# A Mamba and mixture-of-experts layer on eight cores: B's turn, the fold matrix and the first states' exponentials in another order

## The chip, the cores and the metric

One Trainium2 chip (trn2), eight cores, each running the same program on its own part of the data, with no traffic between cores. The metric is the device time of one launch in microseconds (us), that of the slowest core. The span of a core runs from its first to its last instruction; the device time lies a little above the longest span.

The engines, as the profile names them: PE (TensorE, matmuls), PEld (its weight loads), DVE (VectorE), ACT (ScalarE), POOL (GpSimd) and SP (SyncE, which here issues transfers). PSUM is the memory that TensorE writes; it has eight banks of 512 columns of float32 in 128 partitions.

## The reference, cut to what matters

Four sequences of 1,024 tokens, 128 wide. First a state-space layer (256 inner channels, 16 states, rank 64), then a layer norm, then a mixture of eight experts with two chosen per token, and a second layer norm.

```
xz = x @ W_in.T;  xr, z = split(xz)
xs = silu(conv4(xr) + conv_b)
dt_r, b_sel, c_sel = split(xs @ W_x.T, [64, 80])
dt = softplus(dt_r @ W_dt.T + b_dt);  a = -exp(A_log)
h[t] = exp(dt[t] * a) * h[t-1] + (dt[t] * xs[t]) * b_sel[t]
y[t] = h[t] @ c_sel[t] + D * xs[t]
x = layernorm(x + (y * silu(z)) @ W_out.T)
x = layernorm(x + top-2 mixture of eight experts(x))
```

## The kernel before, in words

Each core produces one half (512 tokens) of a sequence. The recurrence runs over all tokens before it, so a core takes two stretches of 512 tokens: the "warm" one, the first half of its sequence (zeros for a core that has the first half itself), and the "main" one, its own tokens. For the warm stretch only the state at its end is needed. It is computed without a scan, as a sum over tokens of dt * xs * b, each decayed to the end of the stretch by exp(a * later), where later is the sum of dt over all later tokens. For the main stretch the recurrence is scanned on VectorE, in two chunks of 256 tokens and eight pairs of states each: sixteen pairs.

The kernel has no planner. Each engine has its own instruction stream, written by hand, and the order in it is the order of issue; engines wait for each other by semaphores (`wait_ge`, `then_inc`). What follows is the part of each stream that the change touches, with line numbers of the kernel before.

TensorE (from L949). It waits for a cleared tile and runs three matmuls of 512 columns over zeros (L952 and 953; a float32 matmul stands in the trace as two passes). Then the projections of warm and main tokens (L962), the gates (L966), the warm projection to dt, B and C (L971, by L983 and 984), the turn of xs (L989), the first two of four warm steps matmuls (L996), the main projection (L977, by L1000 and 1001), which waits by L976 until VectorE has copied B's warm rows out of the same bank, the other two warm steps (L1002 and 1003), and B's turn: four small matmuls with the identity that turn B's 16 warm rows to columns, in bank 7 (L1004 to 1006). Then the main steps (L1011), which wait for VectorE's copy of the main rows (L1007), and the four later sums (L1016, 1017 for the late half of the warm tokens, L1019, 1021 for the early half). From L1218 the order of calls is `skip_in(0)` (the product with D into the bank of y, L1031), `rows_of_b(0)` (a row of B spread over partitions, L1046), `start_state(0)` and `(1)` (the sum over warm tokens, with two columns of B as weights, L1080), `turn_states(0)` (L1091), `rows_for(0)` (C's rows of pair 0 and B's of pair 1), and the start states of the next pairs.

VectorE (from L683). After the conv taps (L703, called for channels groups 0, 1 and 3) it waits for the matrices and forms two small tables from the identity: `fold`, the sum of two halves (L714), and `turn_pick` (L715). TensorE uses `fold` in the sums over pairs (L1039) and `turn_pick` in `turn_states`, which waits for both by L1087. Then it copies B's warm rows from PSUM (L723), the main rows of dt (L725) and of B and C (L726), adds two warm steps (L728), copies the turned B from bank 7 into two columns per state (L732), takes the rest of the rounding (L735), adds the second sum of steps (L738), and forms the products of dt and xs for the main chunk (L743) and the warm halves (L719). It clears the two banks of the start states (L749 and 751; the first is bank 7, which held the turned B) and multiplies the exponentials of the first two states, `BY_DVE = 2`, with the warm products (L755), four instructions by state and half. After those begins the loop of pairs: `drive_in` (L763), `scan` (L778) and `times_c` (L788).

ScalarE (from L482). After softplus of the steps (L542 and 545) it loads the table of Exp (L546). The first two states' exponentials go into two PSUM banks of half size (L586), the late half into one and the early half into the other, state by state; state 1 waits by L585 until VectorE has read state 0's half. Then come the exponentials of the states 2 to 15 (`decay_to_end`, L551), the decays of the scans (`decay`, L561), the copy of the start states (L568) and the carries (L578), in an order written out by hand:

```
for s in range(BY_DVE):
    for k, half in enumerate((LATE, EARLY)):
        act.wait_ge(later_ready, k + 1)
        act.wait_ge(*((f_dve, 2 * (s - 1) + k + 1) if s > 0 else (dt_m_ready, k + 1)))
        act.activation(warm_decay[k], later_bank[:, half], ACT.Exp, scale=a_neg[:, s:s + 1]).then_inc(e_ready, 1)
AHEAD = 4
decay_to_end(2)
decay(0)
```

GpSimd (from L339): its share of the conv (L379), the table `select` (L403), the diagonals of D (L398), a copy of half of the main steps (L386) and half of the main products (L394) after VectorE's L743, and then the products of the exponentials of states 2 to 15 with the warm products (L414), one instruction of 1,024 columns per state.

SyncE issues the loads at the start, then the crossings of steps and products between partition halves (L304 and 310), the experts' first weights (L320) and second weights (L322), each in the order of the stream.

## Time and profile before

| what | us |
|---|---|
| three runs, median (lowest to highest) | 175.87 (170.2 to 177.99) |
| profiled execution | 170.28 |
| its span, slowest core (range of the eight cores) | 168.5 (165.7 to 168.5) |
| VectorE busy, share of the span | 134.5 (80%) |
| TensorE busy, share of the span | 140.8 (84%) |
| ScalarE busy, share of the span | 98.1 (58%) |
| GpSimd busy, share of the span | 84.1 (50%) |

The rows further down come from the profile of one execution. Times in rows are us from the start of the core's span, unless marked as ns. A row of a timeline merges like instructions that follow each other: start, length from the first start to the last end, engine, line, operation, what is written from what, with shapes and count, and in brackets how long the engine was idle before it and who ended that. The granted clock of TensorE is a share of full speed: 1.00 is 2.4 GHz and 0.50 is 1.2 GHz.

### The profile page before, as it was taken

Reading aid. Unit: us, or ns where it says so; the run is one execution under the profiler, and the core shown is the slowest. Engines: PE = TensorE matmul, PEld = TensorE weight load, DVE = VectorE, ACT = ScalarE, POOL = GpSimd, SP = SyncE. Lnnn points to the kernel's source line nnn. Section 1 sums busy time; section 2 is a strip of 40 time slices with the busy share of each in tenths; the row PEclk is TensorE's granted clock in tenths of the full one; section 3 lists DMA queues with packets and bytes.
Section 4 is the critical chain, followed back from the end, with each engine's and each line's share of the span. In section 5 each row is a group of like instructions: output and inputs, shape, how many; then the busy total and the mean of one; then the engine's idle time right before and its main releaser. Section 6 shows DMA issues by size and latency. Waiting matters only on the chain.

```text
span 168.5 us, 2735 instructions; the slowest of 8 cores (165.7 to 168.5 us)
## 1 busy us (share of the span) xinstructions
PE 140.8 (84%) x970; PEld 96.5 (57%) x970; DVE 134.5 (80%) x230; ACT 98.1 (58%) x183; POOL 84.1 (50%) x66
## 2 busy tenths in 40 slices
PE   5996499965799677985979999999998888999780
PEld 2333257520353334433739778777786778999670
DVE  5079747569989999999799999999993389499932
ACT  3098615498997996185484962545541288676300
POOL 3849801759999999994033542616210330013211
PEclk9999968795558997558585999999999999999999
DMA  4600001999960000000000000000000000720101
GB/s 116 192 0 0 0 0 29 202 189 286 329 280 4 0 0 4 0 0 0 0 0 4 2 0 2 4 0 0 0 2 0 4 0 2 200 54 0 31 4 31
DMA packets 4268, 8.30 MB, mean 49 GB/s; under 512 B 589, under 2 KB 2718, under 8 KB 4126
## 3 DMA queue, kind: packets, MB, share of 16 engines
q1 hardware_dynamic: 4110, 8.08, 17.4%
q8 instruction: 8, 0.13, 0.3%
q10 hardware_dynamic: 144, 0.05, 0.1%
q14 instruction: 6, 0.05, 0.1%
HBM read 6.54 MB, written 0.27 MB: 40 GB/s over the span
## 4 chain that ended last, share of the span: by engine, by line
DVE 42%; PE 20%; issue 16%; ACT 8%; POOL 7%; DMA 4%; DVEq 1%; POOLq 0%; ACTq 0%
DVE h L778 16%; DVE AB L763 7%; POOL ef L414 6%; PE bank L953 3%; PE bank L1039 3%; DMA weight<-route_scratch 3%; DVE hc L788 2%; DVE weight L703 2%; PE AB L1180 2%; ACT ef L551 2%; DVE fold L714 2%; DVE hidden_lo L883 2%; DVE hidden_hi L886 2%; PE bank L977 2%; DVE xs_m L703 1%
## 5 line engine op out<-in xcount | busy, mean ns | idle before, releaser
L778 DVE TENSOR_TENSOR_SCAN h<-abar,carry,AB 128x256 f32<-128x256 f32 x60 | 39.9, 728 | 2.3 <-ACT carry L578 1.9
L414 POOL TENSOR_TENSOR ef<-ef,u_w 128x1024 f32<-128x1024 f32 x14 | 32.5, 2393 | 2.8 <-ACT ef L551 2.8
L1039 PE MATMUL bank<-hc,fold 128*64 128x256 f32 x128 | 21.6, 468 | 4.0 <-DVE hc L788 3.8
L788 DVE TENSOR_TENSOR hc<-h,AB 128x1024 f32<-128x1024 f32 x16 | 19.5, 1221 | 1.5 <-PE AB L1046 0.9
L763 DVE TENSOR_TENSOR AB<-u_both,AB 128x1024 f32<-128x1024 f32 x16 | 19.6, 1223 | 0.0
L561 ACT ACTIVATE abar<-dt_both,a_neg 128x1024 f32<-128x1024 f32 x15 | 16.9, 1147 | 2.3 <-DVE h L778 2.3
L1120 PE MATMUL C<-x1t_hi,w_lo 128*128 128x256 f32 x48 | 15.3, 318 | 0.7 <-DVE hidden_lo L888 0.3
L551 ACT ACTIVATE ef<-C,a_neg 128x1024 f32<-128x1024 f32 x14 | 15.7, 1128 | 0.0
L1039 PEld LDWEIGHTS bank<-hc,fold 128*64 128x64 f32 x128 | 9.5, 163 | 10.3 <-DVE hc L788 5.4
L434 POOL TENSOR_TENSOR total<-total,weighted 128x256 f32<-128x256 f32 x8 | 5.9, 737 | 16.5 <-ACT weighted L641 16.4
L664 ACT ACTIVATE hidden<-C,vec 128x256 f32<-128x256 f32 x32 | 12.6, 475 | 2.5 <-PE C L1124 2.2
L1121 PE MATMUL C<-x1t_hi,w_hi 128*128 128x256 f32 x48 | 14.1, 294 | 0.0
L1124 PE MATMUL C<-x1t_lo,w_hi 128*128 128x256 f32 x48 | 14.1, 293 | 0.0
L441 POOL TENSOR_TENSOR total<-total,weighted 128x256 f32<-128x256 f32 x5 | 3.7, 736 | 19.2 <-DVE weighted L876 19.2
L1046 PEld LDWEIGHTS AB<-bc_parts,select 64*128 64x128 f32 x32 | 5.5, 213 | 9.7 <-DVE AB L763 6.8
L419 POOL TENSOR_TENSOR rstd<-vareps,minus_half 128x2 f32<-128x2 f32 x4 | 2.8, 712 | 16.3 <-DVE vareps L806 16.3
L1120 PEld LDWEIGHTS C<-x1t_hi,w_lo 128*128 128x128 f32 x48 | 9.7, 203 | 1.4 <-DVE hidden_lo L888 0.6
L1046 PE MATMUL AB<-bc_parts,select 64*128 64x256 f32 x32 | 9.3, 368 | 1.2 <-DVE AB L763 0.8
L1121 PEld LDWEIGHTS C<-x1t_hi,w_hi 128*128 128x128 f32 x48 | 9.8, 204 | 0.0
L1124 PEld LDWEIGHTS C<-x1t_lo,w_hi 128*128 128x128 f32 x48 | 9.7, 202 | 0.0
L1080 PE MATMUL bank<-ef,b_warm 128*2 128x256 f32 x64 | 6.7, 436 | 3.2 <-POOL ef L414 2.9
L356 POOL TENSOR_TENSOR w_lo<-hidden,w_hi 128x1024 fp32r<-128x1024 f32 x4 | 9.4, 2424 | 0.0
(208 smaller groups left out, 340.6 us busy)
## 6 DMA issues: line engine op xcount, KB each, us to landing
hidden<-in_w SPq DMA_DIRECT2D x4, 512.0 KB, 7.9
w<-in_w SPq DMA_DIRECT2D x1, 2048.0 KB, 14.6
weight<-route_scratch SPq DMA_DIRECT2D x4, 256.0 KB, 5.8
dt_both<-h SPq DMA_DIRECT2D x6, 128.0 KB, 2.4
x_sb<-in_x_t SPq DMA_DIRECT2D x2, 256.0 KB, 3.8
u_both<-u_both SPq DMA_DIRECT2D x4, 128.0 KB, 5.8
mats<-in_mats SPq DMA_DIRECT2D x1, 384.0 KB, 5.5
w_in<-in_w_in SPq DMA_DIRECT2D x2, 128.0 KB, 3.8
```

The source lines that it names most:

```text
L414: pool.tensor_tensor(ef[s % EF_RING][:], ef[s % EF_RING][:], u_w[:], ALU.mult).then_inc(f_pool, 1)
L551: act.activation(ef[s % EF_RING][:], later_bank, ACT.Exp, scale=a_neg[:, s:s + 1]).then_inc(e_ready, 1)
L561: act.activation(abar_of[n], dt_both[:, :, tokens(c)], ACT.Exp, scale=a_neg[:, NS + k:NS + k + 1]).then_inc(abar_ready, 1)
L664: ins = act.activation(after, before, ACT.Gelu_apprx_tanh, bias=b1[:, 2 * pair + i:2 * pair + i + 1])
L763: dve.tensor_tensor(drive, u_both[:, :, tokens(c)], over_groups(b_rows), ALU.mult).then_inc(drive_done, 1)
L778: ins = dve.tensor_tensor_scan(h[n % RING][:, g], abar_of[n][:, g], drive[:, g], carry[c][:, k, g:g + 1], ALU.mult, ALU.add)
L788: dve.tensor_tensor(hc[n % RING][:], h[n % RING][:], over_groups(c_rows), ALU.mult).then_inc(hc_done, 1)
L1039: ins = pe.matmul(ysum_bank[q * Q:(q + 1) * Q, i * TC:(i + 1) * TC], fold[:], hc[n % RING][:, g, :], start=False, stop=(n % NP == NP - 1 a ...
L1046: pe.matmul(bank, select[RK:P, row:row + 2].rearrange("p r q -> p (r q)"), bc_parts[RK:P, tokens(c)], start=True, stop=True).then_inc(read ...
L1120: pe.matmul(bank, lhs_lo, rhs_hi, start=first, stop=False)
L1121: pe.matmul(bank, lhs_hi, rhs_hi, start=False, stop=False)
L1124: return pe.matmul(bank, lhs_hi, rhs_lo, start=False, stop=last)
```

## The change

Five edits.

TensorE runs two matmuls of zeros where it ran three.

On VectorE the tables `fold` and `turn_pick` (with their wait for the matrices) stand behind the second sum of steps (L738), so that the copy of B's warm rows is the first instruction after the conv taps.

On TensorE B's turn stands behind `rows_of_b(0)`, which itself stands behind the later sums; `skip_in(0)` stands behind `rows_for(0)`.

On VectorE the copies of the turned B and the clearing of bank 7 form a function of their own, `states_cleared`, called ahead of the last of the four products (early half, state 1); the clearing of the other bank keeps its place. Each clearing has a semaphore of its own.

On ScalarE the four exponentials run by halves: the late half of both states, then the early half of both. The two banks now belong to the states, so that the early half of a state waits until VectorE has read its late half. VectorE's products follow the same order, and `start_state` waits by it.

```diff
-            sem("d_diag_ready"), sem("h0_cleared"))
+            sem("d_diag_ready"), [sem(f"h0_cleared{i}") for i in range(2)])
...
             act.wait_ge(a_ready, 1)
-            for s in range(BY_DVE):
-                for k, half in enumerate((LATE, EARLY)):
+            for k, half in enumerate((LATE, EARLY)):
+                for s in range(BY_DVE):
                     act.wait_ge(later_ready, k + 1)
-                    act.wait_ge(*((f_dve, 2 * (s - 1) + k + 1) if s > 0 else (dt_m_ready, k + 1)))
-                    act.activation(warm_decay[k], later_bank[:, half], ACT.Exp, scale=a_neg[:, s:s + 1]).then_inc(e_ready, 1)
+                    act.wait_ge(*((f_dve, s + 1) if k > 0 else (dt_m_ready, s + 1)))
+                    act.activation(warm_decay[s], later_bank[:, half], ACT.Exp, scale=a_neg[:, s:s + 1]).then_inc(e_ready, 1)
...
             conv_taps(3)
-            dve.wait_ge(mats_loaded, 16)
-            dve.tensor_tensor(fold[:], ident[:, 0:Q], ident[:, Q:P], ALU.add).then_inc(picks_set, 1)
-            dve.tensor_reduce(turn_pick[:], ident.rearrange("p (t r) -> p r t", t=TILES)[:, 0:2, :], AX_X, ALU.add).then_inc(picks_set, 1)
-
...
+            def states_cleared():
+
+                dve.wait_ge(b_warm_ready, 1)
+                dve.wait_ge(b_warm_cleared, 1)
+                for j in range(2):
+                    ins = dve.tensor_copy(b_warm[:, :, j::2, j], bw_bank[:, :, j::2])
+                ins.then_inc(warm_copied, 1)
+                dve.wait_ge(warm_copied, 2)
+                dve.memset(h0_rows_bank[0], 0.0).then_inc(h0_cleared[0], 1)
...
             dve.tensor_tensor(dt_after[:, 1], dt_w[:, TILES - 2], dt_w[:, TILES - 1], ALU.add).then_inc(late_summed, 1)
-            dve.wait_ge(b_warm_ready, 1)
-            dve.wait_ge(b_warm_cleared, 1)
-            for j in range(2):
-                ins = dve.tensor_copy(b_warm[:, :, j::2, j], bw_bank[:, :, j::2])
-            ins.then_inc(warm_copied, 1)
             dve.wait_ge(bc_rounded, 1)
...
             dve.tensor_tensor(dt_after[:, 0], dt_after[:, 1], dt_w[:, 1], ALU.add).then_inc(late_summed, 1)
+            dve.wait_ge(mats_loaded, 16)
+            dve.tensor_tensor(fold[:], ident[:, 0:Q], ident[:, Q:P], ALU.add).then_inc(picks_set, 1)
+            dve.tensor_reduce(turn_pick[:], ident.rearrange("p (t r) -> p r t", t=TILES)[:, 0:2, :], AX_X, ALU.add).then_inc(picks_set, 1)
             dve.wait_ge(dt_m_ready, 1)
...
             u_of_warm(0, LATE)
             u_of_warm(1, EARLY)
-            dve.wait_ge(warm_copied, 2)
-            dve.memset(h0_rows_bank[0], 0.0).then_inc(h0_cleared, 1)
             dve.wait_ge(u_w_ready, 2)
-            dve.memset(h0_rows_bank[1], 0.0).then_inc(h0_cleared, 1)
-            for s in range(BY_DVE):
-                for k, half in enumerate((LATE, EARLY)):
-                    dve.wait_ge(e_ready, 2 * s + k + 1)
-                    dve.tensor_tensor(ef[s][:, half], warm_decay[k], u_w[:, half], ALU.mult).then_inc(f_dve, 1)
+            dve.memset(h0_rows_bank[1], 0.0).then_inc(h0_cleared[1], 1)
+            for k, half in enumerate((LATE, EARLY)):
+                for s in range(BY_DVE):
+                    if k + s == BY_DVE:
+                        states_cleared()
+                    dve.wait_ge(e_ready, BY_DVE * k + s + 1)
+                    dve.tensor_tensor(ef[s][:, half], warm_decay[s], u_w[:, half], ALU.mult).then_inc(f_dve, 1)
...
-            for _ in range(3):
+            for _ in range(2):
                 pe.matmul(banks[7], warmup[:, 0:P], warmup[:, 0:512], start=True, stop=True)
...
             steps_of_warm(0).then_inc(v_w_ready, 1)
-            for t in range(TILES):
-                ins = pe.matmul(bw_bank[:, t, :], b_warm_rows[:, t * P:(t + 1) * P], ident[RK:RK + NS, RK:RK + NS], start=True, stop=True)
-            ins.then_inc(b_warm_ready, 1)
             pe.wait_ge(main_copied, 1)
...
                 if j == 0 and k < 2:
-                    pe.wait_ge(h0_cleared, k + 1)
+                    pe.wait_ge(h0_cleared[k], 1)
                 for t in reversed(range(TILES)):
-                    pe.wait_ge(*((f_dve, 2 * s + TILES // 2 - t // 2) if s < BY_DVE else (f_pool, s - BY_DVE + 1)))
+                    pe.wait_ge(*((f_dve, BY_DVE * (1 - t // 2) + s + 1) if s < BY_DVE else (f_pool, s - BY_DVE + 1)))
...
-            skip_in(0)
             rows_of_b(0)
+            for t in range(TILES):
+                ins = pe.matmul(bw_bank[:, t, :], b_warm_rows[:, t * P:(t + 1) * P], ident[RK:RK + NS, RK:RK + NS], start=True, stop=True)
+            ins.then_inc(b_warm_ready, 1)
             start_state(0)
             start_state(1)
             turn_states(0)
             rows_for(0)
+            skip_in(0)
             start_state(2)
```

## Rows read from the trace of the kernel before

**Rows 1.** The table of cores.

```profile
core 0: 168.5 us, clock 0.876
```

**Rows 2.** Views of line 953 and tile x_sb: ns min/median/max, first and last start.

```profile
L953 PE MATMUL bank<-ef x6: 1061/1061/1220, 2.0 to 6.4; 128*128 128x512 f32 x6
...
L962 PE MATMUL AB<-x_sb,w_in x8: 592/592/647, 7.3 to 10.3; 128*128 128x512 f32 x8
...
L295 SPq DMA_DIRECT2D x_sb<-in_x_t x1: 417/417/417, 1.2 to 1.2; - x1
...
DMA to landing us min/median/max: 3.7/3.8/3.9
```

**Rows 3.** Timeline of VectorE, core 0.

```profile
15.87 3.47 DVE L714 TENSOR_TENSOR fold<-mats 128x64 f32<-128x64 f32 x1
...
19.45 0.69 DVE L723 COPY gated_y<-bank 16x512 f32<-16x512 f32 x1
23.36 0.68 DVE L725 COPY hc<-bank 64x512 f32<-64x512 f32 x1 [3.23 <-PE bank L977]
...
25.82 0.31 DVE L732 COPY b_warm<-bank 128x32 f32<-128x32 f32 x2 [0.59 <-PE bank L1005]
...
27.51 1.40 DVE L743 TENSOR_TENSOR u_both<-h,xs_m 64x512 f32<-64x512 f32 x2 [0.19 <-ACT h L545]
...
30.29 0.27 DVE L749 MEMSET bank<- 128x256 f32 x1
...
30.81 0.69 DVE L755 TENSOR_TENSOR ef<-AB,u_w 128x512 f32<-128x512 f32 x1
...
38.22 2.66 DVE L778 TENSOR_TENSOR_SCAN h<-abar,carry,AB 128x256 f32<-128x256 f32 x4 [1.64 <-ACT carry L578]
```

**Rows 4.** Timeline of TensorE, core 0.

```profile
20.28 3.04 PE L977 MATMUL bank<-xs_m,mats 128*128 128x512 f32 x4 [2.32 <-DVE gated_y L723]
...
24.73 1.06 PE L1005 MATMUL bank<-mats,gated_y 16*128 16x16 f32 x8
...
31.39 1.02 PE L1021 MATMUL C<-h,ones 128*128 128x512 f32 x2
...
35.37 0.60 PE L1080 MATMUL bank<-ef,b_warm 128*2 128x256 f32 x4 [0.28 <-DVE ef L755]
```

**Rows 5.** Timeline of ScalarE, core 0.

```profile
16.36 1.15 ACT L501 ACTIVATE xs_m<-xs_m 128x512 f32<-128x512 f32 x2
...
32.45 1.24 ACT L586 ACTIVATE AB<-C,a_neg 128x512 f32<-128x512 f32 x2 [1.68 <-PE C L1021]
...
34.52 1.11 ACT L551 ACTIVATE ef<-C,a_neg 128x1024 f32<-128x1024 f32 x1
...
36.55 0.37 ACT L568 COPY h_rows<-bank 128x256 f32<-128x256 f32 x1
```

**Rows 6.** Timeline of GpSimd, core 0.

```profile
15.64 3.62 POOL L403 TENSOR_TENSOR select<-mats 128x2048 fp32r<-128x2048 f32 x1
...
29.06 1.27 POOL L386 COPY dt_both<-h 64x512 f32<-64x512 f32 x2 [8.63 <-DVE u_both L743]
30.41 2.60 POOL L394 TENSOR_TENSOR u_both<-h,xs_m 64x512 f32<-64x512 f32 x2
35.79 25.58 POOL L414 TENSOR_TENSOR ef<-ef,u_w 128x1024 f32<-128x1024 f32 x11 [2.78 <-ACT ef L551]
```

**Rows 7.** Stretches of core 0: busy us and count by engine, PEclk, DMA share, GB/s.

```profile
22.00:24.00 2.00, 2.00 (x5) 1.04 (x4) 0.64 (x1) 0.00 (x0) 0.00 (x0) 0.50 0.00 0
28.00:30.00 2.00, 2.00 (x5) 1.20 (x4) 1.94 (x4) 1.63 (x2) 0.88 (x2) 0.50 0.53 113
```

**Rows 8.** View of line 778, core 0 first, then core 7 (columns as in 2).

```profile
L778 DVE TENSOR_TENSOR_SCAN h<-ef,carry,AB x4: 722/722/747, 122.1 to 124.1; 128x256 f32<-128x256 f32 x4
...
L778 DVE TENSOR_TENSOR_SCAN h<-abar,carry,AB x60: 716/722/747, 35.2 to 117.2; 128x256 f32<-128x256 f32 x60
L778 DVE TENSOR_TENSOR_SCAN h<-ef,carry,AB x4: 722/722/747, 120.4 to 122.3; 128x256 f32<-128x256 f32 x4
```

## The prediction, made before the change was run

> **What bounds the kernel now.** I read the table of cores first: core 0 is the slowest, 168.5 us [rows 1]; its execution took 170.28 us, so 1.8 us lie around the span. All terms below are made on core 0 and against 170.28. The median of the three runs shown, 175.87, lies 5.6 us above this execution and nothing in its profile accounts for that; the forecast is for an execution like the profiled one.
>
> Next the chain that ended last, on the page: VectorE holds the largest share. From the first scan (38.22 us) to the last group of scans (122.1) it works through fifteen pairs of states with little idle time [rows 3, 8], so what happens before 38.22 is a start time for the rest. Then the timelines of the four engines from 0 to 45 us. There the reader is to see four things.
>
> First, six passes of zeros (three matmuls of two passes) fill TensorE from 2.0 to about 7.3, 0.88 us apart ((6.4 - 2.0)/5), and the first projections follow 0.43 us apart ((10.3 - 7.3)/7): 512 columns each time, so the clock rose from 1.2 to 2.4 GHz between the two [rows 2]. The first input tile was issued at 1.2 and lands 3.8 us later, at 5.0 [rows 2]; the zeros, not the load, hold the projections.
>
> Second, the fold sum on VectorE, 64 columns, lasts 3.47 us and ends at 19.34, just behind GpSimd's select table (15.64 + 3.62 = 19.26) [rows 3, 6]. B's row copy stands behind it and starts only at 19.45. TensorE waits 2.32 us for this copy; it was free at 20.28 - 2.32 = 17.96 [rows 4].
>
> Third, from 20.28 (main projection) to 31.39 + 1.02 = 32.41 (last of the later sums) TensorE has no gap; B's turn holds 1.0 us of it [rows 4]. ScalarE's early exponentials wait 1.68 us for its end [rows 5].
>
> Fourth, from 32.41 to the first scan pass 5.8 us: exponentials, products, start state, its copy, the carry [rows 3 to 5].
>
> **The change part by part.** *One pass of zeros less.* Four passes end at 2.0 + 4 x 0.88 = 5.5. The clock rose in core 0 only near 7.3, so the first projection's two passes now run at 0.88: it ends at 7.3 instead of 7.3 + 2 x 0.43 = 8.15. ScalarE and VectorE's conv chain starts on this event, so all that follows moves by 0.9. Bounds: 1.76 if the clock had risen by 5.5; the lower end is below nothing and is the rival on the slow side. I take 0.9, from the row spacing. TensorE's end of its first steps (17.96) becomes 17.05.
>
> *B's rows ahead of the fold.* The copy needs the warm projection and the conv taps, both done when the fold started (15.87). It reads PSUM alone and runs 0.69 us: done at about 16.6 by the old clock of events, ahead of TensorE's 17.96. The main projection starts when TensorE is free: gain 2.32, the whole wait. Its other wait, the last silu on ScalarE, ends at 16.36 + 1.15 = 17.51 [rows 5] and is hidden as well. Lower bound nothing (a rival below).
>
> *The fold and its pick, moved* behind the second sum of steps: GpSimd is idle there, since its next step waits 8.63 us for the u product [rows 6] that VectorE issues after the fold. Alone, the fold has no row. Bounds: a copy of 32 columns takes 0.16 (L732, 0.31 for two), a product of two SBUF tensors of 512 columns 0.70 (L743, 1.40 for two) [rows 3]; 64 columns lie near the first, so I take 0.25, and 0.15 for the pick by the same row. Nobody reads them before the first states are turned.
>
> *B's turn out of TensorE's run:* 1.0 us less between 20.28 and 32.41. The main steps now wait for VectorE's copy of the main rows (0.68) under the warm steps' two matmuls (four half-wide passes, 0.86 at the high clock): hidden. So with every other duration as it was, the later sums end at T = 17.05 + 12.13 - 1.0 = 28.2, against 32.41.
>
> *What the clock makes of T.* That run is 17 passes of 512 columns' worth (4 + 2 + 4 + 2 + 1 + 2 + 2): 7.3 us at 0.43, 15.0 at 0.88. So T lies between 24.35 and 32.05. The granted clock was 0.50, the 1.2 GHz level, at 22 to 24, after the gap that the copy made, and 0.50 again at 28 to 30 [rows 7]. The first low stretch should shrink with the gap. But there is a floor: VectorE's work from the main copy to the first state product took 30.81 - 23.36 = 7.45; less B's copies (0.31) and their wait (0.59), the wait at L743 (0.19), one clearing (0.27), plus fold and pick (0.40) it is 6.5 [rows 3]. The main projection ends at 17.05 + 1.75 = 18.8 at best; the first product starts at 25.3 and ends at 26.0, and now the early half's exponential waits for exactly that product, since it writes the same bank. So T counts as 26.0 at least. Between 26.0 and 28.2 I take the middle, 27.1: gain 5.3 at this point.
>
> The rule in the Trainium skill, page "TensorE: Matmul & The Clock Gate", section "HAM oscillation — how this bites in real kernels", is that the clock falls back over gaps in TensorE's work and a schedule without them stays fast. By it the closed gap would leave the whole run at 2.4 GHz. The trace does not bear that out alone: the row of 28 to 30 us stands at 0.50 with TensorE busy 2.00 of 2.00 us [rows 7].
>
> *Exponentials by halves over both states.* Both late halves now go before T, behind the table load. After T: early exponentials to T + 1.3 (1.24 for two, [rows 5]), first early product T + 0.72 to 1.41, then B's copies and the clearing (0.31 + 0.27) to 2.05, second early product to 2.75, start state to 3.4 (0.60 as before, [rows 4], and 0.05 to begin), copy of the rows to 3.8, turns, one long exponential on ScalarE (1.1), carry at 5.1, scan at T + 5.2. Before it was T + 5.8, the copy standing behind a decay until 36.55 [rows 5]. Gain 0.6; bounds: nothing if B's copies and the clearing (0.58) delay the second product once more, 1.2 if they delay it not at all. The wait added on VectorE (for B's turn) has the second early product and all later VectorE work behind it; TensorE's row spread (0.4, two half-wide passes) and the turn (1.0) end at T + 1.4, as the first product does: no cost, 0.4 at the low clock. GpSimd's loop starts behind the next exponential, T + 2.4 instead of T + 3.4; its own copies and u products (1.27 + 2.60) end before that [rows 6].
>
> *The skip product behind the first rows:* 1.03 us of TensorE (four half-wide passes and their tail, estimated from the 0.43) before the third start state, which is late by about 1; the fourth waits for GpSimd (25.58/11 = 2.33 each, [rows 6]) in any case: nothing, up to 0.8 at the low clock. *Transfers:* the same ones, issued some 3 to 6 us earlier with the steps; the crossings stay ahead of w1 in SyncE's queue, and no wait in the rows of 30 to 38 us names a transfer [rows 3 to 5]. I take nothing; if the first drive waited for its crossing, that wait would add in full.
>
> **Sum.** 5.3 + 0.6 = 5.9 at the first scan. Does it reach the end? Core 7 started its scans at 35.2, 3.0 before core 0, and its last group at 120.4, 1.7 before (122.1) [rows 8]: 1.3 were lost to waits on the way, which at worst takes 1.3 and at best nothing here. I charge half, 0.65. 170.28 - 5.25 = 165.0.
>
> **The rivals.** *No low stretch at all:* T = 26.0, gain 6.4 + 0.6 and nothing lost: 163.3. For it: the gap is gone. Against: 28 to 30 us. This is what the rule of the Trainium skill above gives.
>
> *Low from the main projection on:* T = 32.05, gain 0.4 + 0.6 = 1.0: 169.3. For it: two of the stretches were low; against: it would have to last 15 us.
>
> *The copy waits for GpSimd all the same,* so that this edit does not do what it says: it then starts at 18.3 with the select table's end, the main projection at 19.3 and T = 30.4; gain 2.0 + 0.6 - 0.3 = 2.3: 168.0. For it: the fold's 3.47 us. Against: the fold reads two SBUF tensors and the copy one PSUM bank; the state product at 30.81, with an input in PSUM, took 0.69 while GpSimd's u products ran (30.41 to 33.0) [rows 3, 6].
>
> *The slow side: the clock does not rise after four passes.* Place: TensorE from 5.5 on. The projections, gates, warm projection, turns and first steps are 8 + 4 + 4 + 2 + 2 = 20 passes, 17.6 us at 0.88, ending at 23.1 instead of 17.96; 15.0 more make T = 38.1, 5.7 later; less 0.6: 175.4. It decides from T = 33.0, that is when (33.0 - 24.35)/(38.1 - 24.35), 63% of this work, runs at the low level. Against: the work follows the zeros without a gap.
>
> **How the numbers follow.** Forecast 0.66 (its own range 163.4 to 166.9), no low stretch 0.17, low throughout 0.06, copy waits 0.05, slow side 0.03, the rest 0.03. A change of 2% (3.4 us, below 166.9 or above 173.7) is about what a measurement of this kernel can tell. Faster: nearly all of the first two, 0.81; the third and fourth are within 2%, 0.15; slower 0.04. The range goes from 162.8 (163.3 less a part of the 0.86 by which the shorter zeros could gain more) to 169.5, which takes in the second, third and fourth cases and leaves out the slow side.
>
> **What would show it.** Right: L962 starts near 5.5; the copy L723 starts near 15 and lasts 0.7; no wait of the main projection on it; fold under 0.5; first scan 32 to 33 in core 0. Wrong: the fold's wait returning at another instruction; the second early product waiting over 0.5 for B's turn; a first scan that is 6 earlier with a last scan that is not; L962 all 0.88 apart.

## The result

| | before | after |
|---|---|---|
| median of the runs on one chip, us | 173.03 (4 runs) | 165.53 (4 runs) |
| profiled execution, us | 170.28 | 165.39 |
| its slowest core and span, us | core 0, 168.5 | core 0, 163.5 |
| first scan, core 0 | 38.22 | 31.68 |
| last group of scans, core 0 | 122.1 | 117.7 |

The ratio is 0.9723, 95% interval 0.9695 to 0.9752: faster by 2.8%. Forecast was 165.0; the profiled execution took 165.39. (Executions in which the cores of one half of the chip were held back are left out of all ratios, which is why the ratio is not that of the medians.)

The profile after, core 0, in the order of the groups of before. The first projections (answering to [rows 2]):

```profile
L966 PE MATMUL AB<-x_sb,w_in x8: 592/592/1061, 5.5 to 9.3; 128*128 128x512 f32 x8
```

Their first start is 5.5, with four passes of zeros ahead of it. In this core the first of them still took 1061 ns and the median 592: the clock rose on the way, where before it had risen by their start (592/592/647). This rise is read from the lengths alone; the granted clock of the profile reads 1.00 from 0 to 10 us in this core. In two cores the input is now what holds a part of the projections: in cores 5 and 6 the second four wait 0.58 and 0.44 us for the transfer of `x_sb`.

Timeline of VectorE (answering to [rows 3]; line numbers have moved by a few):

```profile
14.95 0.69 DVE L729 COPY gated_y<-bank 16x512 f32<-16x512 f32 x1
...
21.66 0.22 DVE L741 TENSOR_TENSOR fold<-mats 128x64 f32<-128x64 f32 x1
...
24.89 1.27 DVE L759 TENSOR_TENSOR ef<-AB,u_w 128x512 f32<-128x512 f32 x2
26.35 0.69 DVE L759 TENSOR_TENSOR ef<-AB,u_w 128x512 f32<-128x512 f32 x1 [0.19 <-ACT AB L586]
26.96 0.30 DVE L722 COPY b_warm<-bank 128x32 f32<-128x32 f32 x2
27.39 0.27 DVE L725 MEMSET bank<- 128x256 f32 x1
27.57 0.68 DVE L759 TENSOR_TENSOR ef<-AB,u_w 128x512 f32<-128x512 f32 x1
...
31.68 2.66 DVE L782 TENSOR_TENSOR_SCAN h<-abar,carry,AB 128x256 f32<-128x256 f32 x4 [2.17 <-ACT carry L578]
...
37.74 2.66 DVE L782 TENSOR_TENSOR_SCAN h<-abar,carry,AB 128x256 f32<-128x256 f32 x4 [1.00 <-ACT carry L578]
```

The copy of B's rows (L729) is the first thing done behind the conv taps and lasts 0.69 beside GpSimd's select; the fold (L741), behind that select, lasts 0.22 instead of 3.47. From the copy of the main rows (L731, 18.69) to the end of the first two products (24.89 + 1.27 = 26.16) its timeline names no idle time. The last product comes behind B's copies and a clearing. The second scan waits 1.00 for its carry.

Timeline of TensorE (answering to [rows 4]):

```profile
16.77 1.88 PE L981 MATMUL bank<-xs_m,mats 128*128 128x512 f32 x4
...
23.41 1.02 PE L1022 MATMUL C<-h,ones 128*128 128x512 f32 x2
...
25.01 1.06 PE L1221 MATMUL bank<-mats,gated_y 16*128 16x16 f32 x8
27.76 1.89 PE L1081 MATMUL bank<-ef,b_warm 128*2 128x256 f32 x16 [1.69 <-DVE b_warm L722]
30.23 1.02 PE L1092 MATMUL bank<-turn_pick,h_rows 128*64 128x1 f32 x16 [0.58 <-ACT h_rows L568]
...
31.90 2.07 PE L1032 MATMUL bank<-xs_m,d_diag 128*128 128x256 f32 x4
33.90 1.88 PE L1081 MATMUL AB<-ef,b_warm 128*2 128x256 f32 x16
...
80.88 1.98 PE L1040 MATMUL bank<-hc,fold 128*64 128x256 f32 x8 [0.89 <-DVE hc L792]
```

Timeline of ScalarE (answering to [rows 5]):

```profile
7.33 1.64 ACT L491 ACTIVATE weight<-AB,vec 128x512 f32<-128x512 f32 x2 [3.81 <-PE AB L966]
...
25.66 1.26 ACT L586 ACTIVATE AB<-C,a_neg 128x512 f32<-128x512 f32 x2 [1.05 <-DVE ef L759]
...
31.29 0.26 ACT L578 ACTIVATE carry<-bank,vec 128x4 f32<-128x4 f32 x1 [0.18 <-PE bank L1092]
```

Timeline of GpSimd (answering to [rows 6]):

```profile
14.60 3.62 POOL L403 TENSOR_TENSOR select<-mats 128x2048 fp32r<-128x2048 f32 x1
```

The main projection (L981) has no wait in brackets. The later sums end at 23.41 + 1.02 = 24.43, 8.0 ahead of 32.41. But ScalarE's early exponentials start at 25.66, not at 24.43: they wait 1.05 for a product on VectorE. Then TensorE stands still for 1.69, until B's copies (to 27.26) and the clearing behind them (to 27.66) are done, and the sixteen start-state matmuls (L1081) take 1.89 in one block. The start state's turn takes 1.02. The skip product (L1032) takes 2.07, ahead of the next start states.

Stretches (answering to [rows 7]):

```profile
22.00:24.00 2.00, 2.00 (x7) 0.95 (x5) 1.94 (x4) 1.97 (x4) 0.60 (x1) 1.00 0.66 144
...
26.00:28.00 2.00, 0.31 (x5) 0.14 (x8) 1.68 (x6) 2.00 (x4) 1.28 (x2) 0.87 0.86 183
28.00:30.00 2.00, 1.65 (x16) 0.37 (x8) 1.48 (x2) 1.27 (x3) 1.89 (x1) 0.50 0.45 74
```

The granted clock is 1.00, the 2.4 GHz level, where it was 0.50 before (22 to 24). It falls in the stretch 26 to 28, in which TensorE is busy 0.31 of 2.00 us, and is 0.50 at 28 to 30.

The scans (answering to [rows 8]):

```profile
L782 DVE TENSOR_TENSOR_SCAN h<-abar,carry,AB x60: 718/722/748, 31.7 to 114.6; 128x256 f32<-128x256 f32 x60
L782 DVE TENSOR_TENSOR_SCAN h<-ef,carry,AB x4: 722/722/747, 117.7 to 119.7; 128x256 f32<-128x256 f32 x4
```

The first scan came 6.54 earlier, the last group 4.39 earlier (122.11 to 117.72 in the timeline). So 2.15 of the gain was lost between the two.

### The profile page after: what moved, and what is told of

It reads as the page before. It is cut to its first block, busy times and chain, and to the rows that moved or that the text cites. A ratio compares the mean times of both kernels' runs of the same rounds, so it can differ in the third digit from the quotient of the medians.

```text
span 163.5 us, 2731 instructions; the slowest of 8 cores (161.0 to 163.5 us)
## 1 busy us (share of the span) xinstructions
PE 139.8 (86%) x968; PEld 97.6 (60%) x968; DVE 130.9 (80%) x230; ACT 98.4 (60%) x183; POOL 84.2 (52%) x66
## 3 DMA queue, kind: packets, MB, share of 16 engines
HBM read 6.54 MB, written 0.27 MB: 42 GB/s over the span
## 4 chain that ended last, share of the span: by engine, by line
DVE 39%; PE 32%; issue 16%; ACT 7%; POOL 1%; DVEq 1%; POOLq 0%; ACTq 0%
DVE h L782 15%; DVE AB L767 7%; PE bank L1040 5%; DVE hc L792 2%; DVE weight L703 2%; PE bank L1081 2%; PE AB L1181 2%; PE bank L957 2%; PE AB L1081 2%; ACT ef L551 2%; PE AB L1047 2%; PE AB L1125 1%; PE AB L1122 1%; PE AB L1121 1%; DVE xs_m L703 1%
## 5 line engine op out<-in xcount | busy, mean ns | idle before, releaser
L1040 PE MATMUL bank<-hc,fold 128*64 128x256 f32 x128 | 22.6, 485 | 3.2 <-DVE hc L792 3.0
L1040 PEld LDWEIGHTS bank<-hc,fold 128*64 128x64 f32 x128 | 9.7, 169 | 9.9 <-DVE hc L792 4.1
L1047 PEld LDWEIGHTS AB<-bc_parts,select 64*128 64x128 f32 x32 | 6.2, 238 | 13.2 <-DVE AB L767 8.3
L1047 PE MATMUL AB<-bc_parts,select 64*128 64x256 f32 x32 | 10.2, 401 | 4.1 <-DVE AB L767 3.5
L641 ACT ACTIVATE weighted<-bank,route 128x128 f32<-128x128 f32 x8 | 2.5, 364 | 10.9 <-PE bank L1181 10.9
```

The lines of the kernel that those rows point to most:

```text
L1040: ins = pe.matmul(ysum_bank[q * Q:(q + 1) * Q, i * TC:(i + 1) * TC], fold[:], hc[n % RING][:, g, :], start=False, stop=(n % NP == NP - 1 a ...
L1047: pe.matmul(bank, select[RK:P, row:row + 2].rearrange("p r q -> p (r q)"), bc_parts[RK:P, tokens(c)], start=True, stop=True).then_inc(read ...
```

## The experiments

One per cent of the kernel before is 1.7 us. The table has every run, with the mean over the cores of the start of the first scan, the second scan and the last group of scans, read from the timelines of VectorE. For *skip_back* the means are over six cores: cores 4 and 5 took 637 us in the profiled execution, for a reason that its profile does not name.

| kernel | ratio to before | 95% interval | first | second | last group |
|---|---|---|---|---|---|
| before | 1 | | 37.31 | 42.56 | 121.48 |
| after | 0.9723 | 0.9695 to 0.9752 | 31.14 | 37.16 | 116.67 |
| fold_back | 0.9912 | 0.9886 to 0.9938 | 34.53 | 40.07 | 119.07 |
| fold_one_input | 0.9701 | 0.9682 to 0.9721 | 32.53 | 37.81 | 116.73 |
| skip_back | 0.9618 | 0.9591 to 0.9646 | 30.99 | 36.11 | 114.70 |
| skip_gap | 0.9580 | 0.9553 to 0.9607 | 30.54 | 35.72 | 114.31 |
| skip_gap_filled | 0.9653 | 0.9577 to 0.9729 | 30.66 | 35.77 | 115.27 |
| zeros3 | 0.9797 | 0.9766 to 0.9828 | 31.71 | 37.77 | 117.42 |
| turn_back | 0.9729 | 0.9700 to 0.9757 | 31.19 | 36.87 | 116.05 |
| by_state | 0.9721 | 0.9693 to 0.9748 | 31.27 | 37.12 | 116.25 |
| two_edits | 0.9620 | 0.9597 to 0.9644 | 30.95 | 36.22 | 114.75 |
| skip_gap_again | 0.9603 | 0.9580 to 0.9626 | 30.46 | 35.65 | 114.29 |

**The order of copy and fold.** *fold_back* is the changed kernel with the fold and its pick ahead of the copy of B's rows again.

```diff
             conv_taps(3)
+            dve.wait_ge(mats_loaded, 16)
+            dve.tensor_tensor(fold[:], ident[:, 0:Q], ident[:, Q:P], ALU.add).then_inc(picks_set, 1)
+            dve.tensor_reduce(turn_pick[:], ident.rearrange("p (t r) -> p r t", t=TILES)[:, 0:2, :], AX_X, ALU.add).then_inc(picks_set, 1)
...
             dve.tensor_tensor(dt_after[:, 0], dt_after[:, 1], dt_w[:, 1], ALU.add).then_inc(late_summed, 1)
-            dve.wait_ge(mats_loaded, 16)
-            dve.tensor_tensor(fold[:], ident[:, 0:Q], ident[:, Q:P], ALU.add).then_inc(picks_set, 1)
-            dve.tensor_reduce(turn_pick[:], ident.rearrange("p (t r) -> p r t", t=TILES)[:, 0:2, :], AX_X, ALU.add).then_inc(picks_set, 1)
```

> The kernel after, with the fold and its pick back ahead of the copy of B's rows. Theory: the fold lasts 3.4 us again, the main projection waits 2.3 us and begins about 19.2 in core 0; the clock then falls during it as in the kernel before, so the later sums end 2.3 to 6 us later, first scan 2.3 to 4.5 us later than 31.7, time 1.5 to 4 us above the kernel after (ratio 0.982 to 0.996). Rival: VectorE's own work sets the first product (at 24.9 in core 0), the copy's wait was hidden by it in part, and the loss is under 1 us (ratio below 0.978).

It lost 1.9% against the changed kernel, about 3.2 us. Core 3 is one of its two slowest. Timeline of VectorE there:

```profile
14.74 3.47 DVE L714 TENSOR_TENSOR fold<-mats 128x64 f32<-128x64 f32 x1
```

Timeline of TensorE:

```profile
19.16 2.46 PE L981 MATMUL bank<-xs_m,mats 128*128 128x512 f32 x4 [2.31 <-DVE gated_y L732]
```

Stretches of it (columns as in [rows 7]):

```profile
18.00:20.00 2.00, 0.84 (x2) 0.49 (x3) 0.98 (x3) 0.29 (x1) 1.30 (x3) 1.00 0.00 0
...
22.00:24.00 2.00, 2.00 (x7) 1.56 (x6) 1.91 (x4) 0.60 (x1) 0.00 (x0) 0.50 0.00 0
```

The fold lasts 3.47 again, the main projection waits 2.31 again, and behind that wait the clock is 0.50 with TensorE busy all the time. A low stretch that long (to 30 us) came in cores 3 and 6 alone, whose first scans are at 37.70; in the other six they are at 33.4 to 33.55. Of these, cores 1, 2 and 4, whose main projection started 0.7 sooner (18.5 to 18.7 against 19.4), had a short one from about 19.4 to 22.7, and cores 0, 5 and 7 had none up to 30 us. So the wait costs about 2 where the clock holds (33.47 to 33.55 against 31.5 to 31.8 in five of the eight cores of the changed kernel), and about 6 where a long fall follows it (37.70 against 31.53 in cores 3 and 6).

*fold_one_input* goes the other way: it is the kernel before, with nothing moved. The fold is built by another instruction.

```diff
-            dve.tensor_tensor(fold[:], ident[:, 0:Q], ident[:, Q:P], ALU.add).then_inc(picks_set, 1)
+            dve.tensor_reduce(fold[:], ident.rearrange("p (j q) -> p q j", j=2), AX_X, ALU.add).then_inc(picks_set, 1)
```

> The kernel before, with the fold matrix built where it was built, ahead of the copy of the normalised rows, but by a reduction with one input from SBUF instead of an addition with two. In the kernel before the addition lasted 3.47 us there, beside a select of GpSimd, and 0.22 us behind it in the changed one. Theory (it is an addition with two inputs from SBUF that is held while GpSimd's select runs): the fold takes 0.2 to 0.5 us at its old place, the copy behind it ends 2 to 3 us sooner, the main projection's wait goes, and the first scan comes 2 to 5 us sooner, by what the clock does; ratio 0.975 to 0.99. Rival (whatever VectorE reads of SBUF there is held, or the matrix's data comes late): the fold lasts until the select's end as before, ratio 0.997 to 1.003.

This one line gave 3.0%, as much as the whole change. Timeline of VectorE in its slowest core, 3:

```profile
15.03 0.28 DVE L714 TENSOR_REDUCE fold<-mats 128x64 f32<-128x128 f32 x1
...
15.41 0.69 DVE L723 COPY gated_y<-bank 16x512 f32<-16x512 f32 x1
```

Timeline of GpSimd there:

```profile
14.80 3.61 POOL L403 TENSOR_TENSOR select<-mats 128x2048 fp32r<-128x2048 f32 x1
```

Timeline of TensorE there:

```profile
16.96 1.88 PE L977 MATMUL bank<-xs_m,mats 128*128 128x512 f32 x4
```

The reduction reads the same data at the same place, beside the same select (14.80 to 18.41), and lasts 0.28. So neither the place nor late data held the fold, but its form beside the select. The rival falls. The new form differs in two things, the number of inputs and the operation, and no run parts them. The Trainium skill has a reason for both on its page "SBUF — State Buffer", section "Who interferes with whom": a VectorE instruction with two inputs from SBUF contends with a GpSimd instruction that reads SBUF, for ports that are an exclusive lock, and a reduction never does. The rows agree: 3.47 and 0.28.

The ratio came out below the range expected (0.975 to 0.99). The first scan comes 4.78 sooner in the mean of the cores, of which the wait is 2.3; along with it the low stretch at 20 to 24 us, which all eight cores had before, was short in four cores and absent in four. Part of core 0's gain (first scan 32.75 instead of 38.22) is chance, since there the clock rose earlier in front (over the cores the projections start at 6.65 in the mean, before at 6.82); core 5, with the projections at 7.26 as in core 0 before, has its first scan at 32.65 all the same.

**The skip product.** *skip_back* is the changed kernel with `skip_in(0)` ahead of `rows_of_b(0)` again.

```diff
+            skip_in(0)
             rows_of_b(0)
...
             rows_for(0)
-            skip_in(0)
```

> The kernel after, with the skip product (D times xs) put back ahead of the first row of B, where TensorE has nothing else to do before VectorE's copies of B. Theory: in the kernel after, the skip product runs at the low clock (2.07 us) ahead of the third start state, which makes the second scan wait 1.0 us for its carry; put back, it runs in idle time, so first scan as in the kernel after (31.7 us in core 0, within 0.3), wait before the second scan under 0.3 instead of 1.0, time 0.5 to 1.0 us below the kernel after (about 164.7, ratio to the kernel before about 0.967). Rival: TensorE at the low clock is the bound from 28 us on whatever the order, so the second scan still waits about 1.0 us and the ratio stays at 0.972.

Timeline of TensorE, core 0:

```profile
24.43 1.03 PE L1032 MATMUL bank<-xs_m,d_diag 128*128 128x256 f32 x4
...
32.06 1.03 PE L1081 MATMUL AB<-ef,b_warm 128*2 128x256 f32 x8
```

Timeline of VectorE, core 0:

```profile
31.84 2.66 DVE L782 TENSOR_TENSOR_SCAN h<-abar,carry,AB 128x256 f32<-128x256 f32 x4 [2.17 <-ACT carry L578]
...
36.93 2.66 DVE L782 TENSOR_TENSOR_SCAN h<-abar,carry,AB 128x256 f32<-128x256 f32 x4
```

The skip product takes 1.03 at 24.43, where TensorE has time, and the third start state begins behind `rows_for(0)`. The second scan has no wait. In the table the second scan follows the first by 5.12 instead of 6.02, as it did before (5.25), and the gain is 1.05%. So moving the skip product is what lost about 1.8 us; in the means of the table 0.90 of it lies between the first and the second scan and 0.93 behind the second.

*skip_gap* has it between B's turn and the first start state, where TensorE waits for B's copies.

```diff
             ins.then_inc(b_warm_ready, 1)
+            skip_in(0)
             start_state(0)
...
             rows_for(0)
-            skip_in(0)
```

> The kernel after, with the skip product moved between B's turn and the first start state, into the 1.69 us in which TensorE waits for VectorE's copies of B. Theory: the product (0.9 us at 2.4 GHz) is hidden there; first scan unchanged (31.7 in core 0), wait before the second scan under 0.3, time 0.5 to 1.0 us below the kernel after (ratio about 0.967). Rival one: no change (0.972), as the low clock binds. Rival two: with the gap half filled the clock falls later than 27.7 us, and the gain is over 1 us (ratio below 0.966).

Timeline of TensorE, core 0:

```profile
25.52 1.13 PE L1032 MATMUL bank<-xs_m,d_diag 128*128 128x256 f32 x4
27.28 1.14 PE L1081 MATMUL bank<-ef,b_warm 128*2 128x256 f32 x16 [0.63 <-DVE b_warm L722]
```

Stretches of core 0 (columns as in [rows 7]):

```profile
26.00:28.00 2.00, 1.37 (x17) 0.63 (x18) 1.84 (x6) 2.00 (x3) 1.24 (x2) 1.00 0.97 193
28.00:30.00 2.00, 1.44 (x26) 0.87 (x18) 1.02 (x1) 2.00 (x5) 2.00 (x2) 0.98 1.18 168
30.00:32.00 2.00, 1.07 (x9) 0.14 (x8) 1.87 (x3) 2.00 (x4) 2.00 (x1) 0.50 0.85 217
```

The gap ahead of the start states is 0.63 instead of 1.69, the clock is still 0.98 at 28 to 30, and the sixteen start states take 1.14 instead of 1.89. The first scan is at 29.9 to 30.5 in six cores. In cores 5 and 7 the clock fell at 26 to 28 as in the changed kernel, and their first scans are at 31.85 and 31.70. So with the smaller gap the fall at 26 to 28 came in two cores of eight (in one of eight when the kernel was run again, in five of eight of the changed kernel); it isn't prevented, and at 30 to 32 the clock is 0.50 in core 0 as well. The ratio is that of rival two.

*skip_gap_filled* runs the skip's four matmuls once more ahead of that; the second time overwrites the first.

```diff
             ins.then_inc(b_warm_ready, 1)
+            pe.wait_ge(bc_ready, 1)
+            pe.wait_ge(d_diag_ready, DH)
+            for i in range(DH):
+                pe.matmul(ysum_bank[:, i * TC:(i + 1) * TC], d_diag[:, i, :], xs_m[:, i, tokens(0)], start=(i == 0), stop=(i == DH - 1))
+            skip_in(0)
             start_state(0)
...
             rows_for(0)
-            skip_in(0)
```

> As the run with the skip product between B's turn and the first start state, and the same product once more ahead of it (its result is overwritten), so that TensorE has hardly a gap before the start states. Theory of the gap (the clock falls at 27.7 us because TensorE idled from 26.1 to 27.8): granted clock stays at 1.00 past 30 us in most cores, start states take 0.5 us each instead of 0.95, first scan about 0.8 us earlier than in the kernel after, time 1 to 2 us below it. Rival (the start states with two columns of weights are too little work to hold the clock, gap or not): granted clock 0.50 from about 28 to 31 us on, first scan within 0.3 of the kernel after, time as with one skip product there.

Stretches of core 7 (columns as in [rows 7]), where skip_gap's clock had fallen early:

```profile
26.00:28.00 2.00, 2.00 (x11) 1.58 (x10) 1.68 (x6) 2.00 (x3) 1.46 (x2) 1.00 0.98 203
28.00:30.00 2.00, 1.42 (x27) 0.67 (x27) 1.65 (x2) 1.95 (x4) 1.72 (x1) 1.00 0.92 134
...
36.00:38.00 2.00, 0.81 (x12) 0.11 (x8) 2.00 (x4) 2.00 (x4) 2.00 (x2) 0.50 1.11 279
```

With that gap filled the clock was 1.00 up to 30 us in every core, and all first scans are at 30.07 to 31.01. The time isn't better for it (0.9653, with a wide interval that overlaps skip_gap's): from the second scan to the last group it takes 79.50 in the mean where skip_gap takes 78.59. The place can be read. Between the ninth scan and the tenth stands one group of TensorE's sums over the state pairs, which the turn of x waits for. From the one scan to the other it takes 8.19 where these sums run at the low clock (1.97) and 7.05 where they don't (1.08), in every core of every profile: 8.19 in five of the eight cores here, in none of skip_gap, in none of the six of skip_back, in six of eight of the changed kernel. What sets the clock at that place was not tested apart.

**The other parts, undone one at a time in the changed kernel.** *zeros3* has three matmuls of zeros.

```diff
-            for _ in range(2):
+            for _ in range(3):
                 pe.matmul(banks[7], warmup[:, 0:P], warmup[:, 0:512], start=True, stop=True)
```

> The changed kernel with three matmuls of zeros a projection's clock in front again, as before the change. Theory (the front half is one chain through TensorE, so the matmul taken out is worth its own length, as the prediction counted with 0.9 us): the first projections end 0.85 to 0.95 us later, so do the later sums, the first scan and the last one; ratio to the kernel before 0.977 to 0.979 where the changed kernel has 0.972. Rival 1 (the third matmul keeps TensorE busy up to the projections and so brings the higher clock sooner; in cores 1 and 7 of the changed kernel, where it came early, the projections of line 966 took 3.60 us instead of 4.32): the projections are shorter by up to 0.7 us, the loss is 0.2 us or none, ratio 0.971 to 0.974. Rival 2 (the first projections are held by the input's transfer and not by TensorE): no difference, ratio 0.972.

It lost 0.74% (1.3 us, give or take 0.7 by the two intervals), a little above what was expected. In core 0 the first projections start at 7.25 again and the first scan at 32.75, 1.07 later. Over the cores the main projection starts 0.84 later in the mean and the first scan 0.58. The theory holds in the main: the front half is one chain through TensorE. But the projections start between 6.07 and 7.26 by the core, since the clock rose at different moments, and in cores 2, 3, 4 and 6 the first scan (30.72 to 31.32) is no later than in the same cores of the changed kernel (31.53 to 31.80); in 2, 3 and 4 the projections took 3.60 instead of 4.17 to 4.82. So rival 1 has a part in it.

*turn_back* has B's turn between the warm steps and the main steps; its copies on VectorE stay where the change put them.

```diff
             steps_of_warm(0).then_inc(v_w_ready, 1)
+            for t in range(TILES):
+                ins = pe.matmul(bw_bank[:, t, :], b_warm_rows[:, t * P:(t + 1) * P], ident[RK:RK + NS, RK:RK + NS], start=True, stop=True)
+            ins.then_inc(b_warm_ready, 1)
...
             rows_of_b(0)
-            for t in range(TILES):
-                ins = pe.matmul(bw_bank[:, t, :], b_warm_rows[:, t * P:(t + 1) * P], ident[RK:RK + NS, RK:RK + NS], start=True, stop=True)
-            ins.then_inc(b_warm_ready, 1)
```

> The changed kernel with the turn of B's kept rows back between the warm steps and the main steps. Theory of the prediction (the turn stood in the chain of TensorE that the exponentials wait for, priced at 1.0 us at the lower clock; at the higher clock, which this stretch has in the changed kernel, half): the main steps start 0.5 to 0.9 us later, the later sums end as much later, the first scan 0.5 to 0.8 us later, ratio 0.975 to 0.977; and the clock holds about a microsecond longer, since no matmul of 16 rows stands ahead of the start states, which may give some of it back. Rival (VectorE's floor, not TensorE, sets the exponentials: in the changed kernel they start at 25.66 in core 0, 1.2 us after the later sums' end): the first scan moves by 0.2 us or less, ratio 0.971 to 0.973.

Timeline of TensorE, core 0:

```profile
19.59 1.06 PE L1009 MATMUL bank<-mats,gated_y 16*128 16x16 f32 x8
...
28.29 1.89 PE L1084 MATMUL bank<-ef,b_warm 128*2 128x256 f32 x16 [2.39 <-DVE bank L725]
```

The turn takes its 1.06 at 19.59 and the later sums end 1.15 later (25.58). In core 0 the first scan comes 0.52 later (32.20), the rest being hidden behind VectorE, but over the cores it is the same (31.19 and 31.14), and so is the time. Neither theory is met to the letter: the half microsecond is there in core 0, and by core the first scan moves by between -1.5 and +1.5, with the clock at 28 to 30 us higher in the mean of the cores (0.75, against 0.59 in the changed kernel). The two intervals leave room for 0.7 us either way.

*by_state* has the exponentials and products by state; the copies and the clearing still stand ahead of the last product.

```diff
-            for k, half in enumerate((LATE, EARLY)):
-                for s in range(BY_DVE):
+            for s in range(BY_DVE):
+                for k, half in enumerate((LATE, EARLY)):
                     act.wait_ge(later_ready, k + 1)
-                    act.wait_ge(*((f_dve, s + 1) if k > 0 else (dt_m_ready, s + 1)))
-                    act.activation(warm_decay[s], later_bank[:, half], ACT.Exp, scale=a_neg[:, s:s + 1]).then_inc(e_ready, 1)
+                    act.wait_ge(*((f_dve, 2 * (s - 1) + k + 1) if s > 0 else (dt_m_ready, k + 1)))
+                    act.activation(warm_decay[k], later_bank[:, half], ACT.Exp, scale=a_neg[:, s:s + 1]).then_inc(e_ready, 1)
```

> The changed kernel with the exponentials and products of the first states by state again instead of by half over both. Theory of the prediction: 0.6 us at the first scan (the exponential of the second half waits behind a product that waits for it in turn), ratio 0.975 to 0.977. Rival 1 (what ends ahead of the first scan is TensorE's start states at the lower clock, sixteen products of 1.89 us in pairs, which take the states in order: by state the first state's products are there sooner, by half the sixteen start late): no difference or a gain of up to 0.5 us, ratio 0.969 to 0.973. Rival 2 (the order shifts when GpSimd's states start, and so the moment at which the clock falls): first scans that differ by core by over 1 us.

Timeline of ScalarE, core 0:

```profile
25.82 1.26 ACT L586 ACTIVATE AB<-C,a_neg 128x512 f32<-128x512 f32 x2 [0.53 <-DVE ef L759]
```

Timeline of TensorE, core 0:

```profile
27.93 1.84 PE L1081 MATMUL bank<-ef,b_warm 128*2 128x256 f32 x16 [1.70 <-DVE b_warm L722]
```

The last two exponentials start at 25.82 and the first scan follows 5.96 later (31.78); by halves it was 25.66 and 6.02. No gain by the halves shows, as rival 1 had it, though the intervals leave room for 0.7 us: in either order the sixteen start states wait for B's copies, with the same 1.70 of idle time, and run in one block.

**Two edits alone.** *two_edits* is the kernel before with the one-input fold and two matmuls of zeros. *skip_gap_again* is the same kernel as skip_gap, run beside it.

```diff
-            dve.tensor_tensor(fold[:], ident[:, 0:Q], ident[:, Q:P], ALU.add).then_inc(picks_set, 1)
+            dve.tensor_reduce(fold[:], ident.rearrange("p (j q) -> p q j", j=2), AX_X, ALU.add).then_inc(picks_set, 1)
...
-            for _ in range(3):
+            for _ in range(2):
```

> The kernel before with two edits alone: the fold matrix at its old place by a reduction with one input from SBUF, and two matmuls of zeros for three. Theory (the change's gain is those two, 2.99% by the run of the fold alone and 0.76% by the run with the third matmul of zeros put back; the moved skip product costs 1.0 to 1.4%, and B's turn and the halves are worth nothing): the shares add, ratio 0.960 to 0.965, first scans about 0.9 us ahead of the run with the fold alone, 30.7 to 32.4 us, and no wait of the second scan beyond 0.25 us. Rival 1 (the fold alone had all that can be had in front, and the low stretch of the clock takes the rest back): ratio 0.968 to 0.971. Rival 2 (the halves, B's turn and the copy by row order belong to the gain after all): 0.966 to 0.968, between the two.

The shares add: 2.99% (fold_one_input) and 0.74% (zeros3 against the changed kernel) make 0.9627, and 0.9620 was measured; the ranges of both rivals lie outside its interval. Timeline of VectorE in its slowest core, 6:

```profile
25.63 2.88 DVE L755 TENSOR_TENSOR ef<-AB,u_w 128x512 f32<-128x512 f32 x4
...
31.42 2.66 DVE L778 TENSOR_TENSOR_SCAN h<-abar,carry,AB 128x256 f32<-128x256 f32 x4 [1.64 <-ACT carry L578]
```

Timeline of TensorE there:

```profile
24.59 1.02 PE L1021 MATMUL C<-h,ones 128*128 128x512 f32 x2
...
26.71 0.98 PE L1080 MATMUL bank<-ef,b_warm 128*2 128x256 f32 x8
...
30.26 0.63 PE L1091 MATMUL bank<-turn_pick,h_rows 128*64 128x1 f32 x16 [1.09 <-ACT h_rows L568]
```

The later sums end at 25.61, 1.18 later than in core 0 of the changed kernel, with B's turn still in front of them. But the four products run without a gap, 25.63 to 28.51, since B's copies were made earlier and each exponential has a bank that is free; the start states hardly wait (0.16); and the turn of the first takes 0.63 at the high clock instead of 1.02. The first scan is at 31.42, ahead of that core's 31.68.

> The changed kernel with the skip product between B's turn and the first start state, once more, beside the kernel with two edits alone: which of the two versions is the faster. Theory (the skip product fills TensorE's gap ahead of the start states in both, and the changed kernel's first products start 1 us sooner behind the later sums): 0.955 to 0.961 as in the first run of it, 0.3 to 0.7% below the other. Rival (both come to the same, what differs between them being worth nothing): within 0.2% of each other.

The rival holds: 0.9603 and 0.9620, within each other's intervals. Both beat the changed kernel, by 1.2 and 1.0%.

## Why the prediction came out right, step by step

The time and the range held. The sum came out so near partly by luck, because errors of both signs cancelled; they are added up below.

*Zeros.* 5.5 was forecast for the first projections, 5.55 measured; ScalarE's first activation starts at 7.33 where 7.3 was forecast. The term of 0.9 measured 1.3 (zeros3; with two_edits against fold_one_input 1.4), give or take 0.7.

*B's rows ahead of the fold.* Right in each part: the copy at 14.95 for 0.69 beside GpSimd, no wait of the main projection, the fold at 0.22 (0.25 forecast). The rival that the copy would wait for GpSimd falls. The value of this step was sized as 2.32 and a part of the clock; fold_one_input shows 5.1 for it by itself in the kernel before, fold_back 3.2 in the changed one.

*The end of the later sums.* The forecast weighed 28.2, by the old mix of the clock, and VectorE's floor of 26.0, and took 27.1. Measured: the sums ended at 24.43 and the early exponentials started at 25.66, within 0.4 of the floor. The floor was right, the middle was not; in no core was a stretch between 16 and 24 us low. In this the rival "no low stretch" had the front right, though not the time: the low stretch began in the stretch from 26 to 28, behind TensorE's gap.

*B's turn, 1.0, and the halves, 0.6.* Neither credit shows (turn_back, by_state). They were priced from the end of the later sums on TensorE, but the exponentials wait for VectorE, which the sum itself had as a floor and then didn't apply to these two terms. From the early exponentials' start to the first scan it took 6.02 instead of 5.2. At the new place of B's copies sixteen start-state matmuls wait together, behind a gap of 1.69, and run at 1.2 GHz: 1.89, and 1.02 for the turn.

*The skip product, "nothing, up to 0.8 at the low clock".* This is the cost that was mis-sized most: 1.8 (skip_back). At 1.2 GHz it took 2.07 ahead of the third and fourth start states, which the second scan's carry waits for.

*Waits on the way.* 0.65 was charged, 2.15 measured in core 0, of which 1.0 up to the fifth scan (0.77 at the second, where 43.51 to 37.74 is a gain of 5.77) and 1.14 between the ninth and the tenth (8.19 where it was 7.05). At this last place the sums over state pairs ahead of the turn of x (L1040, 80.88) took 1.98 at the low clock, and VectorE waited 1.32 for what comes of them:

```profile
83.92 0.42 DVE L821 TENSOR_TENSOR x1t_lo<-AB,x1t_hi 128x256 fp32r<-128x256 f32 x1 [1.32 <-ACT x1t_hi L622]
```

Before the change VectorE waited 0.17 there, and the sums, on TensorE of core 0, were at the high clock:

```profile
86.40 1.08 PE L1039 MATMUL bank<-hc,fold 128*64 128x256 f32 x8 [0.89 <-DVE hc L788]
```

With the skip product back in front (*skip_back*, core 0) both losses are gone: 21.18 from the first scan to the fifth instead of 22.51, and 7.04 from the ninth to the tenth. So in core 0 both go with the place of the skip product. The 1.3 that the prediction read off core 7 and charged by half was in the main this second loss: core 7 before has 8.19 and 1.98 there. It comes whole or not at all. By which way the second one reaches so far was not tested by itself; *skip_gap_filled* has it in five cores with the skip product in front.

In sum: forecast 5.9 at the first scan and 5.25 at the end; measured 6.54 and 4.89 (170.28 - 165.39), of which 0.50 was gained behind the last scans, where no term stood. Against the forecast that is 1.44 more at the early exponentials (25.66 for 27.1), 0.82 less from there to the scan, 1.50 less on the way and 0.50 more behind it: terms that miss by up to 1.5, and a sum that misses by 0.36. Of the signs listed as wrong, one showed: a first scan that is 6 earlier with a last scan that is not. Of those listed as right, the first scan at 32 to 33 was missed on the early side (31.68).

## What to carry to other kernels

When an instruction lasts many times as long as its size suggests, first ask what runs beside it, and try another form of it at the same place: one line did here what five edits did. Where a sum has a floor by a second engine, price every later term from that floor, or it is credited twice. Work moved off a chain must go where its engine stands still: the same skip product took 1.8 us less of the kernel's time in front, where TensorE had time, than a few instructions later.

## What was not expected of the hardware

The clock fell in two different settings. After the change it fell in the stretch in which TensorE was busy 0.31 of 2.00 us, and with that gap filled it held past that place: this agrees in kind with the rule of the Trainium skill weighed in the prediction (page "TensorE: Matmul & The Clock Gate", section "HAM oscillation — how this bites in real kernels"). No run parts the gap from the light work beside it.

But in fold_one_input it fell with no gap at all. Stretches of core 0 (columns as in [rows 7]):

```profile
20.00:22.00 2.00, 2.00 (x11) 1.79 (x11) 1.80 (x5) 0.59 (x1) 0.00 (x0) 0.99 0.00 0
22.00:24.00 2.00, 2.00 (x5) 0.88 (x4) 1.90 (x3) 1.57 (x3) 0.41 (x1) 0.50 0.28 60
```

In four cores the clock dipped there and in four it did not, in one execution. What TensorE did a little before was B's turn, eight matmuls of 16 x 16 (19.26 to 20.32). This alone doesn't bring the fall: in two_edits and turn_back the same eight matmuls run at the same place (from 18.5 to 19.8), and the granted clock is 1.00 from 14 to 26 us in all sixteen cores. The cause of these falls stays open. One such fall cost about 1.7: core 6, with one, has its first scan at 33.23, and core 2, without, at 31.57, where the projections started alike (6.56 and 6.59).
